# A gated-linear-attention layer with a quantised FFN on eight cores: later gated outputs, earlier quantised pieces, transposes ahead of a weight load

### Which function is being tuned?

```python
# x: 16 x 2048 x 1024
q, k, v = heads(x @ Wq), heads(x @ Wk), heads(x @ Wv)    # 4 heads, 256 / 512 wide
gk = log_sigmoid(x @ Wgk1 @ Wgk2 + bgk2) / 16
o  = _gla_chunked(q, k, v, gk)      # S_t = diag(exp(gk_t)) S_{t-1} + k_t^T v_t
o  = o * rsqrt(mean(o * o) + EPS) * g_norm_w * silu(x @ Wg)
x1 = layernorm(x + o @ Wo)
W' = round(W / scale) * scale       # scale = max|W| / 127, for W_fc and W_proj
h  = gelu(x1 @ W_fc'.T + b_fc + 2 * (x1 @ A_fc.T) @ B_fc.T)
y  = layernorm(x1 + h @ W_proj'.T + b_proj + 2 * (h @ A_proj.T) @ B_proj.T)
```

### What does the change do?

Four things are moved, and no arithmetic is changed. VectorE computes the gated output of step g-2 in step g after that step's merges, where it computed that of step g-1 after the state update; its store follows. In the step after one that made q and k, ScalarE runs the first half of the gates' exponentials before the copy of V, where it ran both halves after it. The quantised pieces take steps 54 to 120 instead of 61 to 127, and the maxima are spread anew. SyncE issues the four transposes of x1 for the first FFN tile after two of the eight W_fc loads, where it issued them after all eight.

```diff
-    free = [g for g in range(NS) if g not in T1_AT and g != 13][-N_Q:]
+    free = [g for g in range(54, NS) if g not in T1_AT][:N_Q]
...
-            n_max = 1 if g < 17 or g - 1 in QK_AT or g % 8 == 3 else 2
+            n_max = 1 if g < 17 or g - 1 in QK_AT else 2
         else:
-            n_max = 0 if g - 1 in QK_AT else 1
+            n_max = 1
...
# SyncE
-                if 1 <= g <= NS:
-                    t, c, h = tch(g - 1)
-                    e.wait_ge(s["ve_og"], g)
+                if g >= 2:
+                    z = g - 2
+                    t, c, h = tch(z)
+                    e.wait_ge(s["ve_og"], z + 1)
                     e.dma_start(out=og_s[t * 512 + c * 128:t * 512 + (c + 1) * 128, h * 512:(h + 1) * 512],
-                                in_=og[(g - 1) % 4]).then_inc(s["so%d" % ((g - 1) % 4)], 16)
+                                in_=og[z % 4]).then_inc(s["so%d" % (z % 4)], 16)
...
             for i in range(8):
+                if i == 2:
+                    load_x1t(0)
                 e.dma_start(out=wfc[:, i * 4096:(i + 1) * 4096],
                             in_=wfc_s[:, i * 4096:(i + 1) * 4096]).then_inc(s["wf%d" % i], 16)
-            load_x1t(0)
...
# ScalarE
-            def gate_out(q):
-                for oo in range(2):
+            def gate_out(q, halves):
+                for oo in halves:
...
                 u = g - 1
+                if u in GK_AT and u in QK_AT:
+                    gate_out(GK_AT[u], (0,))
...
                 if u in GK_AT:
-                    gate_out(GK_AT[u])
+                    gate_out(GK_AT[u], (1,) if u in QK_AT else (0, 1))
...
# VectorE
                     merge(quantised(g), 0)
                     merge(quantised(g), 1)
+                if 0 <= z < NS:
+                    e.wait_ge(s["gp_r"], z + 1)
+                    if z >= 4:
+                        e.wait_ge(s["so%d" % (z % 4)], 16 * (z // 4))
+                    e.scalar_tensor_tensor(out=og[z % 4], in0=O[z % 2][:], scalar=col(C_R + z % 4), op0=ALU.mult,
+                                           in1=gs[z % 4], op1=ALU.mult).then_inc(s["ve_og"], 1)
...
-                if 0 <= u < NS:
-                    e.wait_ge(s["gp_r"], u + 1)
-                    if u >= 4:
-                        e.wait_ge(s["so%d" % (u % 4)], 16 * (u // 4))
-                    e.scalar_tensor_tensor(out=og[u % 4], in0=O[u % 2][:], scalar=col(C_R + u % 4), op0=ALU.mult,
-                                           in1=gs[u % 4], op1=ALU.mult).then_inc(s["ve_og"], 1)
```

More of the change, by code:

```diff
@@ L105, in piece_plan @@
     assert not maxima and not copies, (maxima, copies)
-    assert [g for g in free if steps[g] and any(kinds[p] == ("qp", 0) for p in steps[g])][0] > done["bp"] + 4
+    assert free[32] > next(g for g in steps if any(kinds[p][0] == "bp" for p in steps[g])) > done["bp"]
     return kinds, steps
@@ L797, in _ @@
             gate_in(0)
-            gate_out(0)
+            gate_out(0, (0, 1))
             gate_in(1)
-            gate_out(1)
+            gate_out(1, (0, 1))
             e.wait_ge(s["const"], 64)
```

### What does the profiler show before the change?

One profiled execution on the slowest core, in us unless ns is written; L12 is line 12 of the kernel. 1 busy time (PEld: TensorE's weight loads), 2 busy tenths in 40 slices (PEclk: granted clock), 3 DMA queues, 4 the chain that ended last, 5 costly groups with the idle time before them and its releaser, 6 DMA issues.

```text
span 2089.1 us, 32083 instructions; the slowest of 8 cores (2077.1 to 2089.1 us)
## 1 busy us (share of the span) xinstructions
PE 2006.5 (96%) x9776; PEld 903.6 (43%) x9776; DVE 875.7 (42%) x1435; ACT 768.2 (37%) x1267; POOL 536.7 (26%) x739
## 2 busy tenths in 40 slices
PE   5999999999999999998899999999999999999998
PEld 2444444444444444443344444444444444444443
DVE  3566677776777666665302032112220322122202
ACT  3576655556666656641130402203003022030130
POOL 3332223322232223231820050040230500403300
PEclk9999999999999999999999999999999999999999
DMA  9946463445555355489606337055063370551531
GB/s 155 178 144 181 127 162 112 119 118 167 155 168 159 109 129 141 133 202 230 200 26 176 101 88 208 8 151 152 31 176 97 89 213 1 152 151 34 178 108 65
DMA packets 186675, 276.50 MB, mean 132 GB/s; under 512 B 111392, under 2 KB 128032, under 8 KB 183008
## 3 DMA queue, kind: packets, MB, share of 16 engines
q1 hardware_dynamic: 182608, 253.04, 43.2%
q0 software_dynamic: 3904, 21.40, 6.4%
HBM read 215.83 MB, written 54.53 MB: 129 GB/s over the span
## 4 chain that ended last, share of the span: by engine, by line
PE 85%; ACT 4%; DMA 4%; issue 3%; DVE 2%; SPq 2%; POOL 0%; DVEq 0%; ACTq 0%; POOLq 0%
PE r L755 21%; PE r L536 10%; PE r L621 9%; PE r L700 8%; PE r L596 8%; PE o L723 7%; PE r L723 7%; PE pt L723 3%; PE psc L723 3%; PE r L670 2%; PE o L649 2%; DMA mem<-mem 1%; SPq L287 1%; ACT L817 1%; PE o L654 1%
## 5 line engine op out<-in xcount | busy, mean ns | idle before, releaser
L860 ACT ACTIVATE mem<-r,cols 128x512 bf16<-128x512 f32 x256 | 198.9, 777 | 798.3 <-PE r L755 798.3
L755 PE MATMUL r<-mem,wts 128*128 128x512 bf16 x2048 | 443.5, 379 | 0.6 <-ACT mem L860 0.6
L755 PEld LDWEIGHTS r<-mem,wts 128*128 128x128 bf16 x2048 | 200.3, 98 | 242.4 <-issue 1.0
L621 PE MATMUL r<-wts,mem 128*128 128x512 bf16 x1024 | 244.5, 382 | 9.5 <-ACT mem L817 6.7
L471 POOL TENSOR_SCALAR lnc<-lnc 128x1 f32<-128x1 f32 x64 | 31.5, 493 | 843.0 <-DVE lnc L1012 744.8
L596 PE MATMUL r<-wts,mem 128*128 128x512 bf16 x1024 | 243.6, 381 | 0.0
L536 PE MATMUL r<-mem,wts 128*128 128x512 bf16 x1024 | 236.7, 385 | 5.1 <-DVE mem L885 3.1
L700 PE MATMUL r<-wts,mem 128*128 128x512 bf16 x1024 | 224.5, 382 | 8.3 <-DVE mem L1031 8.3
L1031 DVE TENSOR_TENSOR mem<-r,mem 128x512 f32<-128x512 f32 x64 | 44.1, 691 | 377.8 <-PE r L700 377.8
L723 PE MATMUL r<-mem 128*128 128x512 bf16 x640 | 190.8, 379 | 0.8 <-DVE mem L1049 0.8
L723 PE MATMUL o<-mem 128*128 128x512 bf16 x640 | 190.6, 379 | 0.6 <-DVE mem L1049 0.6
(11 more groups left out here) (95 smaller groups left out, 2153.6 us busy)
## 6 DMA issues: line engine op xcount, KB each, us to landing
mem<-wpj_s SPq DMA_DIRECT2D x120, 512.0 KB, 4.2
mem<-WfcT SPq DMA_DIRECT2D x64, 512.0 KB, 4.6
mem<-WpjT SPq DMA_DIRECT2D x64, 512.0 KB, 5.3
og_s<-mem SPq DMA_DIRECT2D x128, 128.0 KB, 4.3
mem<-xin SPq DMA_DIRECT2D x32, 512.0 KB, 6.9
y<-mem SPq DMA_DIRECT2D x31, 512.0 KB, 5.8
mem<-Wo SPq DMA_DIRECT2D x16, 512.0 KB, 4.7
wfc_s<-mem SPq DMA_DIRECT2D x32, 256.0 KB, 3.3
```

What stands on the lines that cost most here:

```text
L621: mm = e.matmul(out=R[1][:], lhsT=x0[:, k * 512 + c * 128:k * 512 + (c + 1) * 128], rhs=wg[:, h * 4096 + k * 512:h * 4096 + (k + 1) * 512] ...
L755: mm = e.matmul(out=R[o % 2][:], lhsT=wfc[:, o * 1024 + k * 128:o * 1024 + (k + 1) * 128], rhs=x1T[:, k * 512:(k + 1) * 512], start=(k == ...
L860: e.activation(out=h1[:, o * 512:(o + 1) * 512], in_=R[o % 2][:], func=AF.Gelu, scale=col(C_SF), bias=col(C_BFC + o)).then_inc(s["ac_h"], 1)
```

### How long did it take before?

| | |
|---|---|
| time, median of three | 2091.72 us |
| the profiled execution: its time, its span | 2090.69 us, 2089.1 us |
| TensorE busy | 2006.5 us (96%) |
| VectorE busy | 875.7 us (42%) |
| ScalarE busy | 768.2 us (37%) |
| TensorE busy from 100 to 300, 300 to 500, 500 to 700 us | 190.77, 190.34, 191.91 of 200 us |
| TensorE busy from 900 to 960, 960 to 1020 us | 51.52, 51.32 of 60 us |
| share of the DMA engines in these two | 0.99, 0.97 |
| TensorE busy from 1200 to 1400 us | 199.44 of 200 us |
| VectorE's gated output waiting for GpSimd, 100 to 900 us | 78.4 us in 50 waits |

### What was predicted before the run?

TensorE was taken to bound the kernel wherever the change acts, so only its waits could be saved: 9, 4, 5, 8 and about 4 us make 30 us, less 4 for new waits, 26 us; 2066 us, 8 in 10 between 2050 and 2084.

### Did it help?

Run time went down by 2.5%.

The changed kernel takes 2041.1 us (median) against 2091.72 us before: the ratio on record is 0.9751, with a 95% interval of 0.9712 to 0.9791 (the two medians divided give 0.9758). The forecast was 2066 us, between 2050 and 2084; the gain came out at about twice the size that was forecast, outside the range. The profiled execution of the changed kernel has a span of 2038.1 us, on core 5; all eight cores lie between 2033.3 and 2038.1 us, where before they lay between 2077.1 and 2089.1 us.

A forecast was written before the change was run, and what follows sets the result against it.

The forecast's parts named there:

- The waits inside the steps: In the steps, TensorE's waits shrink: 9 of 14.0 us for merges, 4 of 5.3 us for Silu.
- Four us off for new waits in steps 54 to 75: Steps 54 to 75 now carry merges and up to three maxima per four steps: 4 us taken off the gain.
- The end of the stage: Around the stage's end, merges cost 7.4 us; pieces ending at step 120 mostly miss the crowd of transfers: 5 us.
- The projections and the clock: Second projection's residual add, 8.3 us wait: transposes behind two loads save 8 us; fewer stalls give about 4 us at lower clock.
- The way to the other side: Steps 54 to 75: VectorE becomes the limit, TensorE waits for mask and state, about 2103 us; slower by over 0.5%: 0.05.

### Why was the prediction wrong?

The direction and the mechanisms were right; the sum was too small by half. The step that failed is the price of the waits inside the steps: 13 us were counted from the rows of TensorE's waits (9 for merges, 4 for Silu), and the two edits aimed at them shortened these steps by 31 us.

The main cause of the measured gain is VectorE's and ScalarE's order inside the steps: the gated output behind the merges of the next step, and half of the exponentials ahead of V's copy. These two parts alone brought the kernel from 2090.8 to 2054.9 us, 36.0 us of the 51. Putting both back into the changed kernel lost 42.8 us. The kernel before shows the chain at one late merge (start, duration, engine, line; ScalarE's load of a table and Silu behind the exponentials, its sum of squares, VectorE's gated output and merges, TensorE's state product):

```profile
785.61 1.28 ACT L817 ACT_TABLE_LOAD   x1
786.90 0.60 ACT L817 ACTIVATE mem<-r 128x512 bf16<-128x512 f32 x1
787.39 0.59 ACT L824 ACTIVATE mem<-o 128x512 bf16<-128x512 f32 x1
...
789.41 0.75 DVE L987 SCALAR_TENSOR_TENSOR mem<-o,cols,mem 128x512 bf16<-128x512 f32 x1 [2.25 <-POOL cols L459]
790.07 1.27 DVE L931 SCALAR_TENSOR_TENSOR mem<-mem,r 128x512 bf16<-128x512 f32 x2
...
790.90 0.38 PE L670 MATMUL r<-mem 128*128 128x512 bf16 x1 [0.30 <-DVE mem L931]
```

**The waits inside the steps (forecast: 9 of 14.0 us for merges, 4 of 5.3 us for Silu).** This step failed in size, and in part in place. With the two parts alone steps 0 to 120 became 30.8 us shorter on the mean of the eight cores (25.9 us on the slowest core of each). Steps 61 to 120, where the pieces lie, gave 14.6 us, of which 13 steps with a late merge gave 0.84 us each. Twelve steps with a late Silu gave 7.5 us, most of them 0.66 us each (5.42 to 4.76 us); two of them lie before 100 us, where the rows that were summed begin. Both are above the forecast, and one reason is that a wait row holds only the idle time in front of a matmul. A late merge cost 0.85 us of a step, and the rows show 0.31 and 0.22 us of it, because the matmuls that had followed one another in 0.21 us each take their full 0.38 us when they start one by one. The other 8.6 us came from five steps of the first third (22, 30, 34, 48 and 49), for which the forecast had no term: in four of them the profiled core shows TensorE waiting for other work of VectorE. In step 22 a maximum and a copy that TensorE waits for stood behind the gated output, and the step went from 7.25 to 5.41 us; the others were not taken apart. VectorE in step 22 before:

```profile
191.99 0.75 DVE L987 SCALAR_TENSOR_TENSOR mem<-o,cols,mem 128x512 bf16<-128x512 f32 x1 [2.69 <-POOL cols L459]
192.66 1.21 DVE L1000 TENSOR_REDUCE cols<-mem 128x1 f32<-128x1024 f32 x1
193.78 0.68 DVE L870 CAST mem<-r 128x512 bf16<-128x512 f32 x1
```

**Which of the two does it.** The prediction gave the merges to the gated output's place and Silu to the exponentials. The runs show both acting on the same merges. ScalarE's exponentials, with a table load of 1.28 us behind them, make Silu late, the sum of squares stands behind Silu, GpSimd's scale behind that, the gated output behind the scale, and the merge behind the gated output. In the steps 79 to 120, with a piece and no maximum, the earlier exponentials alone saved all that the two save together (8.3 us, against the kernel with both put back), the gated output's place alone 3.2 us. In steps 54 to 78, where VectorE also takes maxima, the gated output's place is worth more: 5.3 us for the exponentials, 10.5 us for the gated output, 15.1 us for both. In steps 0 to 53 it is 10.1 and 12.5 us, and 19.8 us for both.

**Four us off for new waits in steps 54 to 75.** Steps 54 to 78 took 8.4 us longer than with the two parts alone. Of that, 3.0 us are the low-rank products of seven more pieces and 3.8 us the longer step 77, which now has the exchange of W_proj's scale between partitions; step 89, which had it before, became shorter by 3.4 us. That leaves about 1.6 us for new waits, so the deduction was too large. On the profiled core the 5.7 us of waits for merges that the changed kernel still has all lie between 410 and 600 us, 3.2 us of them in step 77.

**The end of the stage (forecast: 5 us, from the pieces).** The mechanism held: the place of the pieces was the larger part. Steps 121 to 127 gained 10.5 us on the mean of the cores. The two parts inside the steps, with the pieces still at the end, gave 2.9 us of them. Moving the pieces away gave the rest: with the old piece plan put back alone these steps took 45.6 us in place of 36.0 us. 3.0 us of that (seven low-rank products of 0.43 us) only moved to earlier steps, which leaves 4.6 to 6.6 us against the 5 us of the forecast. What delayed the stores for which the merges waited, the transposes ahead of them in SyncE's queue or the crowd of loads, no run separates.

**The projections and the clock (forecast: 8 us, and 4 us for the clock).** This was right: 9.6 us on the mean of the cores, 10.7 us on the slowest. With only the transposes put back behind all eight loads, TensorE waited 9.5 us for the residual add on the profiled core, and its projections took 66.5 us in place of 55.3 us. Before, 8.3 us of the 10.7 us were the wait, and 2.4 us were the lower granted clock behind it, at which 32 matmuls took 9.29 us, where 32 take 6.91 us in the steps. With the 1.7 us that the eight V matmuls lost behind the longest late merge (3.41 against 1.73 us) the clock comes to about 4 us.

**The way to the other side (VectorE becomes the limit in steps 54 to 75).** It did not come to pass, but it was near. With the earlier pieces and transposes and without the two parts, those steps took up to 7.4 us in place of 5.19 us, and the kernel 2083.8 us: 7.6 us less than the kernel before beside it, although the projections alone had gained 9.6 us. So by difference the earlier pieces give nothing without the two parts. With them they are worth 8.4 us by the run that put the old plan back, mostly as a loss that differs by core: without them the cores lay between 2034.0 and 2052.4 us, with them between 2033.3 and 2038.1 us.

What stays open: the gated output and the exponentials are not additive (19.9 and 14.8 us put back one by one, 42.8 us together). Transposes and pieces cost 8.7 and 8.4 us one by one and 13.9 us together, but the runs with the old piece plan alone lie 7.3 us apart, so that difference shows nothing. The delays of transfers that separate the cores differ from run to run, and no kernel isolated them. The gated output alone and the exponentials alone were not tried on the kernel before; nor was the later store without the later gated output, or the earlier pieces with the old spread of the maxima.

### What carries over to other kernels?

Look on every in-order engine for an instruction that waits for a late input ahead of one that another engine waits for; moving the first behind the second, one step later, cost little that the traces show (0.5 us of new waits of the low-rank product for the state update) and gave most of the gain together with an earlier start of its input. Measure a wait by the lengthening of the step against its neighbours without the wait, not by the idle time in the wait rows: here 0.85 us stood behind 0.53 us of idle. Compare parts by all cores: the last steps before took 43.3 to 50.2 us, and the slowest core of one kernel is not the slowest of the next. And price a change by parts together: the same move of work paid 8.4 us behind the reordered engines, and by difference nothing without.

### What did the runs show of the hardware?

A transpose of the gated output held SyncE's queue for 1.9 to 9.2 us in the kernel before (32 of them, median 3.5 us), while one of eight plain loads of 1 MB took 0.7 us of the queue on average (5.43 us for all). Four transposes of x1 took 27.67 us of that queue behind eight loads and 12.48 us behind two. Whatever stands behind a transpose in the queue, a piece's store here, is late by that.

The granted clock fell after the longest wait of TensorE at the end of the steps (4.5 us): the eight V matmuls behind it took 3.41 us at a granted clock of 0.50 (944.9 to 949.5 us), and eight took 1.73 us a step later at 1.00 (from 953.58 us), the lower and the higher of the two levels, 1.2 and 2.4 GHz. The Trainium skill, "TensorE: Matmul & The Clock Gate", section "Wait — 56ns, not 53.3ns?", gives 426.7 and 215.7 ns from start to start for 512 columns at the two levels. By this rule the trace agrees: 3.41 us and 1.73 us are 0.426 and 0.216 us for each matmul.
